# Channel-major attention and norms, statistics and row spreading on TensorE, two-bank passes, gates chosen for two steps at once

## What was changed

`w2` and the experts' first layer become plain fp32 products; the splitting passes on ScalarE and GpSimd go. Attention and all norms stay channel-major: `center_h`, `out_proj` and `center_hh`/`center_g` are whole-width products, the squares are summed by products with small columns (`var_a_`, `stat_b`, used by `mean_sq` and `var_c_`), and each inverse deviation is brought back over the channels by `spread`, four times a step, in place of the transposes of `u_tok` and `y_tok`. The denominators are computed transposed. ScalarE handles two PSUM banks in one pass (`gate_tanh`, `low_k`, `copy_v`, `relu1`) and VectorE two units in one pass. The gate choice runs once for two steps (18 parts instead of 21). VectorE's reductions over channels and most of GpSimd's products are gone. The setup loads and all orders and banks are new.

```diff
-GATE_STEPS = 21
+GATE_STEPS = 18
...
+BATCH = 2
...
-                last_term = len(PART_TERMS) - 1
-                for term, (weights, data) in enumerate(PART_TERMS):
-                    w, src = w2_parts[weights][:, m * P:(m + 1) * P], h1_parts[s % 2][data][:, 0:n]
...
+                w, src = w2_w[:, m * P:(m + 1) * P], h1[s % 2][:, 0:n]
+                if m < 4:
+                    for img in range(2):
+                        pe.matmul(bank(W2_B[s - 1][m] + img, n), w[half(img)], src[half(img)], start=True,
+                                  stop=True).then_inc(s_done, 1)
...
+            def center_h(r):
...
+                pe.matmul(bank(XC_B[r - 1], n), cst("center"), h_ring[r % H_SLOTS][:, 0:n], start=True,
+                          stop=True).then_inc(xc_done, 1)
...
-                    mm = pe.matmul(ps[0:tw, XT_B[r - 1], k * P:(k + 1) * P], h_ring[r % H_SLOTS][:, k * tw:(k + 1) * tw],
-                                   cst("center"), start=True, stop=True)
-                mm.then_inc(xt_done, 1)
...
-            def channels_u(r):
-                pe.wait_ge(utok_set, r)
-                to_channels(U_B[r - 1], u_tok, r).then_inc(ut_done, 1)
...
+                    mm = pe.matmul(dst[:, :, k, :], sq_a[r % 2][:, k * tw:(k + 1) * tw],
+                                   cst("stat_a").rearrange("p (a i) -> p a i", a=2), start=True, stop=True)
+                mm.then_inc(vara_done, 1)
+
+            def spread(b, src, s, done):
+
+                nt, tw, n = size(s)
+                for k in range(nt):
+                    for img in range(2):
+                        g = 2 * k + img
+                        mm = pe.matmul(ps[half(img), b, k * tw:(k + 1) * tw], src[0:tw, g:g + 1].to_broadcast([tw, C]),
+                                       ident[0:tw, 0:tw], start=True, stop=True)
...
+                    dst = ps[span * k:span * (k + 1), DEN_B[t - 1], 0:tw]
+                    pe.matmul(dst, eps_w[:, :], ones[:, 0:tw], start=True, stop=False)
+                    pe.matmul(dst, k_m[image_of(t)][:, :], q_ring[t % Q_SLOTS][:, k * tw:(k + 1) * tw], start=False,
+                              stop=True).then_inc(den_done, 1)
...
+                pe.matmul(bank(WO_B[t - 1], n), kv_o[image_of(t)][:, :], q_s[t % 2][:, 0:n], start=True,
+                          stop=True).then_inc(wo_done, 1)
+
+            def stat_b(b, src, s):
...
+                    mm = pe.matmul(ps[0:tw, b, STAT + 2 * k:STAT + 2 * k + 2], src[:, k * tw:(k + 1) * tw], cst("stat_b"),
+                                   start=True, stop=True)
...
+                pe.matmul(bank(WC_B[t - 1], n), cst("center"), hh[:, 0:n], start=True, stop=False)
...
+                pe.matmul(bank(WC_B[t - 1], n), cst("center"), g_b[t % 2][:, 0:n], start=False, stop=True).then_inc(wc_done, 1)
...
+                if m < 4:
+                    act.activation(pair(dst, n), ps[:, b:b + 2, 0:n], ACT.Tanh, bias=b2_half[:, m:m + 1],
+                                   scale=0.5).then_inc(th_set, 1)
...
+                if m < 4:
+                    t = by_tile(th[g % TH_SLOTS][:, 0:2 * n])
+                    dve.scalar_tensor_tensor(t, t, 1.0, x_pair(s, m), ALU.add, ALU.mult).then_inc(gated_set, 1)
...
-            def sum_channels(dst, src, nt, tw, done):
-                dve.tensor_reduce(dst[0:tw, 0:2 * nt], groups(src, tw, 2 * nt), AX_X, ALU.add).then_inc(done, 1)
```

More of the change, by code:

```diff
@@ new lines @@
+XC_B = (0, 2, 3, 5, 4, 1, 0, 3)
+SU_B = (0, 0, 2, 5, 3, 2, 7, 7)
+SH_B = (0, 4, 5, 5, 7, 0, 0, 7)
+Q_B = (0, 0, 0, 2, 3, 0, 7, 7)
+KVO_B = (3, 1, 0, 4, 4, 6, 0, 3)
+DEN_B = (1, 4, 0, 6, 4, 5, 0, 4)
+INV_B = (1, 3, 0, 3, 3, 5, 0, 1)
+WO_B = (7, 1, 0, 2, 3, 5, 3, 1)
+SG_B = (7, 4, 3, 5, 4, 1, 1, 4)
+WC_B = (6, 2, 1, 2, 7, 1, 0, 5)
+SY_B = (1, 2, 0, 0, 0, 2, 0, 5)
+RT_B = (1, 2, 0, 0, 0, 2, 0, 5)
+GT_B = (6, 7, 3, 1, 0, 5, 0, 5)
+EO_B = (3, 6, 3, 7, 1, 2, 2, 2)
+OUT_B = (0, 0, 1, 6, 0, 2, 1, 0)
+KV_B = (6, 6, 6, 4, 4, 6, 0, 4)
@@ L153 @@
+KVJ_B = (1, 0)
+KVW_B = (3, 0)
+W2_B = (
+    (0, 2, 0, 2, 0),
+    (1, 3, 1, 3, 1),
+    (0, 2, 0, 6, 0),
+    (2, 4, 2, 4, 2),
+    (3, 0, 2, 0, 2),
+    (6, 1, 6, 1, 6),
+    (2, 4, 2, 2, 7),
+    (4, 6, 6, 4, 6),
+)
+H1_B = (
+    (6, 6, 3),
+    (4, 4, 4),
+    (4, 5, 4),
+    (4, 6, 4),
+    (3, 2, 5),
+    (6, 6, 6),
+    (1, 0, 0),
+    (0, 0, 0),
 )
 H2_B = (
[L155 to L160, removed]
@@ L161 @@
-    (2, 0, 5, 1, 1, 5),
-    (1, 4, 6, 7, 5, 3),
-)
[L164 to L168, removed]
+    (1, 3, 2, 6, 2, 6),
+    (7, 2, 6, 1, 7, 2),
+    (2, 3, 0, 2, 0, 2),
+    (4, 7, 5, 6, 2, 5),
+    (1, 4, 2, 3, 4, 2),
+    (3, 4, 6, 7, 6, 3),
+    (4, 7, 3, 6, 7, 4),
+    (3, 5, 4, 0, 3, 7),
+)
+GS_B = (
+    (),
+    (),
+    (),
+    (),
+    (),
+    (),
+    (),
+    (),
+)
 def build(nc, x, pack, raw_weights, gates_d, out):
@@ L187, in build @@
         packed = sb("packed", [P, PACK_W])
-        w2_parts = parts("w2", [P, 5 * P])
-        ew1_parts = parts("ew1", [P, 3 * P])
+        w2_w = sb("w2_w", [P, 5 * P])
+        ew1_w = sb("ew1_w", [P, 3 * P])
+        raw = {"w2": w2_w, "ew1": ew1_w}
         bias_w = sb("bias_w", [P, P])
@@ L203, in build @@
         h1 = ring("h1_", 2, [P, N])
-        h1_parts = [parts(f"h1_{k}", [P, N]) for k in range(2)]
-        th = ring("th", TH_SLOTS, [P, N])
-        gated = ring("gated", GATED_SLOTS, [P, N])
+        th = ring("th", TH_SLOTS, [P, 2 * N])
         h_ring = ring("h_ring", H_SLOTS, [P, N])
         q_ring = ring("q_ring", Q_SLOTS, [P, N])
[L209 to L215, removed]
+        hn = ring("hn", HN_SLOTS, [P, N])
+        hv = ring("hv", HV_SLOTS, [P, N])
+        xc = ring("xc", 2, [P, N])
+        sq_a = ring("sq_a", 2, [P, N])
+        var_a = ring("var_a", 2, [TOP_TILE, 4 * NT_MAX])
+        rstd_u, rstd_h = ring("rstd_u", 2, stat), ring("rstd_h", 2, stat)
+        u_a = ring("u_a", 2, [P, N])
         eq = sb("eq", [P, N])
@@ L244, in build @@
[L244 to L249, removed]
+        inv = ring("inv", 2, [P, TOP_TILE])
@@ new lines, in build @@
+        q_s = ring("q_s", 2, [P, N])
+        h2 = ring("h2", 2, [P, N])
+        sq_b = sb("sq_b", [P, N])
+        ms_b, rms_b = ring("ms_b", 2, stat), ring("rms_b", 2, stat)
+        g_b = ring("g_b", 2, [P, N])
+        hh = sb("hh", [P, N])
+        wc = ring("wc", 2, [P, N])
+        sq_c = sb("sq_c", [P, N])
+        var_c, rstd_c = ring("var_c", 2, stat), ring("rstd_c", 2, stat)
+        y = ring("y", 2, [P, N])
+        rh = sb("rh", [P, N // 2])
+        GB = BATCH * NT_MAX * 2
+        gates_shape = [TOP_TILE, GB * E]
@@ new lines, in build @@
+        g_logit, g_w1, g_o1, g_rest, g_equal, g_w2, g_o2, g_d, g_m = (
+            sb(f"g_{n}", gates_shape) for n in ("logit", "w1", "o1", "rest", "equal", "w2", "o2", "d", "m"))
+        g_all = sb("g_all", [TOP_TILE, GB * C])
+        g_shift, g_exp = sb("g_shift", [TOP_TILE, GB * E + GB]), sb("g_exp", [TOP_TILE, GB * E + GB])
+        g_max, g_i1, g_i2, g_tot, g_inv, g_dif, g_th, g_r1 = (
+            sb(f"gs_{n}", [TOP_TILE, GB]) for n in ("max", "i1", "i2", "tot", "inv", "dif", "th", "r1"))
@@ L289, in build @@
[L289 to L299, removed]
@@ L327, in x_view, with x_pair, pair, tiles_to @@
             return by_tile(x_tile[s % 2][:, at:at + nt * TILE])
-        def unit_count(s, u):
-            return UNITS * (s - 1) + u
-        def w3_count(g):
-            s, u = g // UNITS, g % UNITS
-            return 10 * s + (10 if u == UNITS - 1 else u + 1)
-        def groups(ap, tw, n):
-            return ap[0:tw, 0:n * C].rearrange("p (g c) -> p g c", c=C)
-        def per_group(ap, tw, n):
-            return ap[0:tw, 0:n].unsqueeze(2).to_broadcast([tw, n, C])
-        def per_channel(name, tw, n):
-            return cst(name)[0:tw].unsqueeze(1).to_broadcast([tw, n, C])
+        def x_pair(s, m):
+            xc_, xr, _, _ = x_layout(s)
+            nt = tiles(s)
+            qw = W // nt
+            if m < 3:
+                rows = x_tile[s % 2][:, 0:2 * xc_[1]].rearrange("p (g r) -> p g r", g=2 * nt)
+                return rows[:, :, m * qw:m * qw + TILE]
+            return by_tile(x_tile[s % 2][:, xr[0]:xr[0] + 2 * nt * TILE])
+        def pair(ap, n):
+            return ap[:, 0:2 * n].rearrange("p (i n) -> p i n", i=2)
+        def tiles_to(s):
+            return sum(tiles(k) for k in range(1, s + 1))
+        def loads_to(f):
+            return sum(1 for k in DRAM_STEPS if k <= f and k % 2 == f % 2)
+        def spreads_to(f):
+            return sum(3 for k in range(1, f + 1) if k not in DRAM_STEPS)
+        def batch_of(f):
+            return (f - 1) // BATCH
+        def group_at(f):
+            return sum(2 * tiles(k) for k in range(batch_of(f) * BATCH + 1, f))
+        def batch_size(b):
+            steps = range(b * BATCH + 1, (b + 1) * BATCH + 1)
+            return sum(2 * tiles(k) for k in steps), max(tile_tokens(k) for k in steps)
         block = ctx.enter_context(nc.Block())
@@ L523, in kv_prod @@
```

(150 more changed lines are left out.)

1160 lines of the change are left out of this document (464 added, 696 removed), and 8 rows, old and new, of the table W2_B.

## The computation

```
h  = tok(x)                      # per pixel: t = 3x3 unfold of x (576 values)
                                 # s = sigmoid(relu(t W1 + b1) W2 + b2); (t*s) W3 + b3 -> 64 channels
h  = concat(cls, h)              # 3137 tokens x 64
a  = layernorm(h)
u  = rmsnorm(a, w_norm1)         # q, k, v = u w_qkv;  q, k = elu + 1
kv = sum over tokens of k v^T (8 heads);  z = 1 / (q . sum k + eps)
h2 = a + (q kv z) w_out + b_out
h  = h + h2 + rmsnorm(h2, w_norm2)
y  = layernorm(h)                # router: softmax of 6 logits, top 2, softmax of those
h  = h + sum over the top 2 of gate * expert(y)   # expert: 64 -> 64 -> 64 -> 64, relu
```

## Where the time went without the edit

| | before |
|---|---|
| median of 3 runs | 262.48 us (262.33 to 264.35) |
| profiled execution | 262.42 us, span of its slowest core 260.5 us |
| spans of the 8 cores | 253.7 to 260.5 us |
| TensorE (PE) busy | 224.2 us (86%), 1624 matmul records |
| VectorE (DVE) busy | 179.7 us (69%), 479 instructions |
| ScalarE (ACT) busy | 138.0 us (53%), 308 |
| GpSimd (POOL) busy | 121.8 us (47%), 101 |
| PE busy in 40 to 80 us | 39.17 us |
| PE, DVE busy in 120 to 160 us | 33.24, 33.92 us |
| PE, DVE busy in 160 to 200 us | 35.61, 33.63 us |
| PE, DVE busy in 200 to 230 us; mean granted clock | 22.14, 23.32 us; 0.72 |
| chain that ended last | PE 48%, DVE 14%, issue 11%, DMA 10%, POOL 7%, ACT 6% |

### One profiled run, no edit

The page is one execution under the profiler, slowest core; times in us unless marked ns, Lnnn a source line. Parts: engine busy times, 40 slices in busy tenths (PEclk is TensorE's granted clock), DMA queues, the critical chain, the costliest instruction groups (busy, mean ns, idle before and its releaser), DMA issues.

```text
span 260.5 us, 5020 instructions; the slowest of 8 cores (253.7 to 260.5 us)
## 1 busy us (share of the span) xinstructions
PE 224.2 (86%) x1624; PEld 122.3 (47%) x1624; DVE 179.7 (69%) x479; ACT 138.0 (53%) x308; POOL 121.8 (47%) x101
## 2 busy tenths in 40 slices
PE   2999989998999999599968968998987666899783
PEld 1356346544567556365644634763524143335231
DVE  1167546824567849779799957588899993985644
ACT  2267377936589719457684664444434544045220
POOL 0111676006410789999786282208988671032000
PEclk9999999999999999889999997999999955799898
DMA  6945230235005003000040280095810027929141
GB/s 151 264 166 169 90 134 3 67 129 190 4 3 195 4 0 107 3 0 0 4 109 3 67 165 4 3 193 118 162 30 15 22 74 145 196 58 203 48 107 53
DMA packets 11837, 22.50 MB, mean 86 GB/s; under 512 B 964, under 2 KB 9380, under 8 KB 11812
## 3 DMA queue, kind: packets, MB, share of 16 engines
q1 hardware_dynamic: 11812, 22.19, 33.5%
HBM read 20.43 MB, written 1.76 MB: 85 GB/s over the span
## 4 chain that ended last, share of the span: by engine, by line
PE 48%; DVE 14%; issue 11%; DMA 10%; POOL 7%; ACT 6%; SPq 1%; DVEq 0%; POOLq 0%; ACTq 0%
PE ps L434 7%; DMA x_tile<-x_rows 7%; PE ps L454 6%; PE ps L474 6%; PE ps L658 4%; DVE gh L1439 4%; PE ps L649 4%; PE ps L635 3%; DMA gate_sp<-gates_d 3%; POOL rms_b L1014 3%; ACT th L790 2%; PE ps L490 2%; PE ps L666 2%; PE ps L514 2%; PE ps L524 2%
## 5 line engine op out<-in xcount | busy, mean ns | idle before, releaser
L1151 DVE SCALAR_TENSOR_TENSOR gated<-th,x_tile 128x448 f32<-128x448 f32 (+1 forms) x72 | 40.1, 596 | 9.7 <-ACT th L790 9.2
L790 ACT ACTIVATE th<-ps,b_half 128x448 f32<-128x448 f32 (+1 forms) x72 | 38.0, 597 | 9.6 <-PE ps L454 8.2
L1439 DVE SCALAR_TENSOR_TENSOR gh<-ps,eb_neg,gate_sp 128x448 f32<-128x448 f32 (+1 forms) x48 | 27.8, 617 | 12.8 <-DMA gate_sp<-gates_d 4.6
L956 ACT ACTIVATE f<-ps,packed 128x448 f32<-128x448 f32 (+1 forms) x48 | 25.7, 586 | 20.6 <-PE ps L649 10.8
L434 PE MATMUL ps<-x_tile,packed 128*64 128x448 f32 (+1 forms) x128 | 27.7, 561 | 7.2 <-DMA packed<-pack 4.8
L474 PE MATMUL ps<-gated,packed 128*64 128x448 f32 (+1 forms) x128 | 26.8, 525 | 0.2 <-DVE gated L1151 0.2
L1014 POOL TENSOR_TENSOR rstd_u<-var_u,exponent 112x8 f32<-112x8 f32 (+1 forms) x8 | 12.3, 1534 | 31.0 <-DVE var_u L1171 30.9
L658 PE MATMUL ps<-gh,packed 128*64 128x448 f32 (+1 forms) x96 | 23.2, 571 | 2.1 <-DVE gh L1439 1.9
L649 PE MATMUL ps<-f,packed 64*64 64x448 f32 (+1 forms) x192 | 21.2, 527 | 2.1 <-ACT f L956 1.1
L1023 POOL TENSOR_TENSOR h_low<-h,h_high 128x448 fp32r<-128x448 f32 (+1 forms) x8 | 8.3, 1032 | 24.2 <-ACT h_high L778 17.5
L434 PEld LDWEIGHTS ps<-x_tile,packed 128*64 128x64 f32 x128 | 9.5, 154 | 19.7 <-issue 9.5
(11 more groups left out here) (149 smaller groups left out, 505.6 us busy)
## 6 DMA issues: line engine op xcount, KB each, us to landing
gate_sp<-gates_d SPq DMA_DIRECT2D x12, 672.0 KB, 7.8
x_tile<-x_rows SPq DMA_DIRECT2D x6, 672.0 KB, 6.4
x_tile<-x_rows SPq DMA_DIRECT2D x6, 560.0 KB, 5.0
gate_sp<-gates_d SPq DMA_DIRECT2D x4, 339.0 KB, 5.0
x_tile<-x_rows SPq DMA_DIRECT2D x4, 336.0 KB, 3.4
out<-out_t SPq DMA_DIRECT2D x12, 112.0 KB
packed<-pack SPq DMA_DIRECT2D x1, 630.0 KB, 12.0
gate_sp<-raw_weights SPq DMA_DIRECT2D x1, 320.0 KB, 8.3
```

Of the source, the lines that this page charges most:

```text
L790: act.activation(th[g % TH_SLOTS][:, 0:n], bank(W2_B[s - 1][u], n), ACT.Tanh, bias=b2_half[:, u // 2:u // 2 + 1], scale=0.5).then_inc(th_s ...
L956: act.activation(f1[k % 4][:, 0:n], bank(H1_B[f - 1][j], n), ACT.Relu, bias=cst("eb1")[:, j // 2:j // 2 + 1]).then_inc(f1_set, 1)
L1151: dve.scalar_tensor_tensor(by_tile(gated[g % GATED_SLOTS][:, 0:n]), by_tile(th[g % TH_SLOTS][:, 0:n]), 1.0, x_view(s, u), ALU.add, ALU.mul ...
L1439: dve.scalar_tensor_tensor(gh[k % 4][:, 0:n], bank(H2_B[f - 1][j], n), eb2_neg[:, j:j + 1], gate_sp[f % 2][:, j % 2 * (E // 2) + j // 2, 0 ...
```

## Measured

The kernel now needs 18.5% more time.

The kernel after takes 310.84 us (median of 4 runs, 310.46 to 311.62), the one before 262.4: a ratio of 1.185, 95% interval 1.181 to 1.189. The change costs 48.4 us. The profiled execution took 310.87 us, its slowest core 309.0 us.

What follows compares the result with a forecast made beforehand. The prediction took TensorE, busy 224 of 260 us, to set the pace. 262 us plus 47 of added TensorE work minus 20 recovered gave 289 us, range 266 to 304.

Steps and rivals of the forecast that it cites:

- Costs of spreads, statistics and centring: TensorE per full step: second norm's centring plus 1.6 us, spreads net plus 2.2, statistics plus 2.6; 47 us with smaller terms.
- Plain fp32 for three fp32r products: In w2 and the first expert layer: one fp32 product about 0.8 us, three fp32r products 0.79, so nothing gained.
- Idle time to be recovered: TensorE's 36 us without a matmul: freed VectorE and a higher late clock were to give back 20 us.
- The clock: From 200 to 230 us: granted clock of 0.72 should rise as TensorE fills up, part of the 20 us recovered.
- The way to a faster kernel: Spreads and statistics drop into hidden TensorE waits, 93 us after second image's sums shrink a third: 248 us; faster 0.13.

## Afterwards

### Why the prediction was right in its direction and too low in its size

The prediction was 289 us, 266 to 304, and slower with 0.83; the kernel took 310.8 us against 262.4. The reason given, more work on the engine that sets the pace, is the one that the runs show.

**Main cause.** TensorE was busy 224.2 of 260.5 us before, and 277.4 of 309.0 after: 53.2 us more work on the engine that was already the busiest. Statistics by thin products (20.0 us of busy time on their lines), four spreads a step (28.2), the second norm's two centring products (14.1) and plain fp32 in `w2` and the experts' first layer came in; transposes of about 1 us a step went. Taking three quarters of most statistics products away brought 310.8 to 299.9 us, thinning the spreads alone brought it to 300.2, both together without one centring product to 285.0, for 12.0, 10.6 and 30.3 us less of TensorE's busy time. Time moved with busy time nearly one to one (10.9, 10.6 and 25.9 us). The 46.5 us that VectorE lost and the 55.8 us that GpSimd lost went with only 4.7 us less idle time of TensorE.

**Costs of spreads, statistics and centring.** The prediction read them from the profile before at 0.8, 0.87 and 0.8 us; the profile after has 0.77 to 0.92, 0.71 to 0.88 and 0.83 to 0.95. This step held, a little low for spreads and for whole-width products (the starts 61.22 to 62.07, taken as 0.8, are 0.85 apart). It summed to 47 us more work, and the busy time rose by 53.2.

**Plain fp32 for three fp32r products: priced at nothing, wrong in TensorE's work.** The prediction took 0.79 us for three fp32r products from a group whose following product belonged to other work, and held it equal to one fp32 pair. In a run of four pairs on end the kernel before takes 0.67 us a pair (47.04 to 49.71), fp32 takes 0.80 to 0.85. The lines of these products were busy 49.7 us before and 57.8 after. With plain fp32 alone put into the kernel before, TensorE was busy 4.7 us longer on the average of the cores, 9.3 on the slowest, which had a lower clock. That is most of the 6 us by which the work was undercounted. What it cost in time is less sure: that kernel took 267.5 us against 263.3, a ratio whose interval of 0.999 to 1.024 holds 1, and fp32r products put back into the kernel after gave 313.1 us, no gain, at a lower granted clock. On the page "FP8 and Floating Point Precision", section "TensorE Precision Notes", the Trainium skill says that true FP32 makes four passes through the array. The trace agrees: a pair of fp32 products takes 0.80 us, a single pair of fp32r products 0.20 (67.14 to 67.34 us before), so that three stay below the one in fp32.

**Idle time to be recovered: 20 us claimed, 4.7 found. This is the step that failed most, 15 of 22 us.** The prediction reasoned that a freed VectorE would shorten waits that are 36 us of the span, and took 20 us off without a row that adds up to it. The longest waits of TensorE (line, releaser: us in total, times, longest), before and, behind the gap, after:

```profile
PE ps L434 <- DMA packed<-pack: 4.8, 1, 4.8
PE ps L490 <- DVE y_tok L1324: 4.5, 2, 3.1
...
PE ps L431 <- DMA x_tile<-x_rows: 9.5, 1, 9.5
PE ps L660 <- DVE g_all L1325: 4.8, 1, 4.8
PE ps L697 <- DVE gh L1341: 3.9, 3, 2.4
```

All waits of TensorE that VectorE ended come to 15.7 us before, less than the 20 to be recovered, and to 11.9 after, 7.2 of them (4.8 and 2.4) at one place, the last gates. There the gates of step 5 go through DRAM from 257.2 to 271 us while TensorE has little else to do. And the first matmul starts at 9.5 us instead of 4.8, behind reordered loads. With the old order of loads and without most of the last gate choice, aimed at 8 to 10 us of that, the kernel still took 312.0 us: the wait for the choice fell from 4.8 to 0.9 us and the next product's grew from 2.4 to 6.7. No slowest core of the eight kernels came under 28 us of idle time.

**The clock.** The prediction counted on a higher granted clock in the late part as TensorE fills up. The mean did rise, 0.945 to 0.978 on the slowest core, and from 200 to 240 us it is 1.00 where it had been 0.72 from 200 to 230, so this part held; around the wait for the last gates, 262 to 272 us, it is 0.62. The gain lies in the busy time, and it did not save the sum.

**The way to a faster kernel,** spreads and statistics dropping into hidden waits and the part after the second image's sums shrinking by a third, fell: from 80 to 160 us TensorE is busy all 80 us after the change, against 36.9 + 33.2 before, those products show 2.5 us of idle time before them in all, and the part after the sums grew from 93 to 111 us.

**What stays open.** With the products thinned there are still 22.9 us more of busy time than before (247.1 against 224.2). They hold the rest of spreads and statistics, the other centring product, the transposed denominators and inverses, and fp32; they were not told apart further. The new orders by themselves, beside the start and the last gates, and the gates chosen for two steps at once were not run apart. Why the granted clock differs between cores and kernels is open too.

### What to carry to other kernels

When one engine is busy nearly all of the time, price a change by that engine's time, from starts of successive groups of like shape, and take pairs that stand on end. Do not credit idle time of the pacing engine as recoverable unless its releaser, followed back through DMAs, is something the change makes shorter, and add those waits up first; here VectorE had ended 15.7 us of them, and with VectorE and GpSimd relieved of 102 us together the idle time fell by 4.7. A matmul that replaces a reduction on a half-idle engine is free only where the array has room.

### What the runs showed of the hardware

A product with 2 or 4 moving columns costs as much as one with 16: 48 records of 2 columns were busy 5.5 and 5.6 us in the kernel after, 48 of 4 columns 5.7, and 48 of 16 columns 5.3 before. With 128 of the 448 spread records left, the spread line fell from 28.2 to 12.3 us of busy time; four such records take 0.20 to 0.35 us between starts where sixteen take 0.77 to 0.92.

At the start of every kernel TensorE ran at half pace: the first 16 records of 224 columns took 3.25 us from 9.47 us in the kernel after, and the four records of a pair of 448 columns 1.69 us at 15.97 us, but 0.76 us at 19.53. The Trainium skill, page "TensorE: Matmul & The Clock Gate", section "What's actually happening", says that the throttled state, 1.2 GHz, is the default and that activity releases the full 2.4 GHz; the trace agrees in the paces, 1.69 against 0.76 us, though its row of the granted clock reads 1.00 from 0 to 40 us. With the first matmul 4.5 us earlier, by the old order of loads, the kernel was only 2.8 us ahead at 27 us: three short waits that the later start is spared (0.39 us for x, 1.32 instead of 0.70 for the weights, 0.57 for the gated `th`) took most of the rest.

The clock also fell where TensorE was never idle. In the kernel after it was 0.83 from 130 to 140 us on seven of the eight cores, all 10 us busy, with sixteen spread records taking 1.76 us at 135.60 where they take 0.9 elsewhere, behind some 6 us of mostly thin products; the eighth core, at 1.00 there, ended first, at 303.1 us. In the kernel with fp32r products it was 0.66 in the same ten microseconds, at 10.00 us busy, and that kernel's cores ended between 300.4 us (clock 0.971) and 311.1 us (0.936). A saving on the array is not seen in the metric where one core of the eight is granted a lower clock.
